# Flamingo block on one core: down weight read twice in the first up half, cosines stored two steps later

### Which function is being tuned?

```python
# attention-like mixing: per position, 3 cosine similarities of ctx with its neighbours
sim = stack([cos(ctx, shift_right(ctx)), cos(ctx, ctx), cos(ctx, shift_left(ctx))])
att = repeat(sim, C, axis=1)
x = x + tanh(g_xattn) * einsum('bit,oi->bot', unfold3(layernorm(x)) * att, w_xattn)
# feed-forward
h = layernorm(x)                                   # hidden 1024
shared = relu(h @ up_w) ** 2 @ down_w              # 1024 -> 2048 -> 1024
routed = ((h @ fc1_w) @ expert_w * sum(top2(h @ gate_w))) @ fc2_w
x = x + tanh(g_ffn) * (layernorm(shared + routed) * ln_gamma + ln_beta)
```

### Which lines change?

The first 14 chunks of the down weight are read a second time: first into rows of `hid` that the hidden values do not yet use, and squared from there; the read into `big` stays where it was, for the split. The squares then run over tiles 1 to 11 instead of 2 to 15, the sum is formed at tile 11 instead of 15, the scale at tile 14 instead of 16, and chunks 0 to 14 are split at tiles 15 to 19 (before: 0 to 8 at 17 to 19). GpSimd takes five chunks instead of four, three ahead of the first weighing and two behind it. The split of the expert product (`W2_SPLIT`) moves some tiles back. In the later blocks the cosines are stored behind the load of tile 18 instead of 16, and read back behind that of tile 19.

```diff
@@ -176,6 +176,8 @@
         e_in, f2_in, f1_in = sem("e_in"), sem("f2_in"), sem("f1_in")
         upraw_in = [sem(f"upraw_in{k}") for k in range(IT // 2)]
         dnraw_in = [sem(f"dnraw_in{k}") for k in range(IT)]
+
+        dnsq_in = [sem(f"dnsq_in{k}") for k in range(IT - 2)]
         x_in = [sem(f"x_in{k}") for k in range(BB - 1)]
         x_first_in = [sem(f"x_first_in{k}") for k in range(BB)]
         ctx_in = sem("ctx_in")
@@ -218,14 +220,16 @@
         r_half, nrm_half, fin_half = sem("r_half"), sem("nrm_half"), sem("fin_half")
 
         EARLY = NSLOT - NR
-        W2_SPLIT = {5: (0, 1), 6: (1, 2), 9: (2, 3), 11: (3, 4)}
-        DN_SQUARE = {t: (t - 2,) for t in range(2, IT)}
-        DN_SQUARE[5] += (IT - 2,)
-        DN_SQUARE[7] += (IT - 1,)
-        SCALE_T = 16
-        DN_SPLIT = {17: (0, 3), 18: (3, 6), 19: (6, 9)}
-        DN_LATE = range(9, IT)
-        DN_POOL = [5, 8, 11, 14]
+        W2_SPLIT = {8: (0, 1), 9: (1, 2), 12: (2, 3), 13: (3, 4)}
+
+        DN_SQUARE = {1: (0,), 2: (1,), 3: (2,), 4: (3, 14), 5: (4, 15), 6: (5, 6), 7: (7, 8), 8: (9,), 9: (10,),
+                     10: (11,), 11: (12, 13)}
+        SQUARED = [c for t in sorted(DN_SQUARE) for c in DN_SQUARE[t]]
+        DN_ROW = [2, 3, 4, 5, 6, 7, 2, 3, 4, 5, 6, 7, 4, 5]
+        SUM_T, SCALE_T = 11, 14
+        DN_SPLIT = {15: (0, 3), 16: (3, 6), 17: (6, 9), 18: (9, 12), 19: (12, 15)}
+        DN_LATE = range(15, IT)
+        DN_POOL = [1, 4, 7, 10, 13]
         DN_DVE = [c for c in range(IT) if c not in DN_POOL]
         SIM_T = (3, 6, 9, 12)
         COS_T = 13
@@ -256,6 +260,10 @@
 
         def b_of(m, j):
             return j % 2 if isinstance(m, int) and m == 0 else 0
+
+        def dn_first(c):
+
+            return hid[:, DN_ROW[c] * T:(DN_ROW[c] + 1) * T] if c < IT - 2 else dn_raw(c)
 
         def dn_raw(c):
 
@@ -324,17 +332,29 @@
             def load_dn(c):
                 sp.dma_start(dn_raw(c), w_down[P * c:P * c + P, :]).then_inc(dnraw_in[c], 16)
 
+            def load_dn_first(c):
+                if c >= 6:
+                    used = DN_ROW.index(DN_ROW[c]) if c < 12 else c - 4
+                    sp.wait_ge(dn_sq, SQUARED.index(used) + 1)
+                sp.dma_start(dn_first(c), w_down[P * c:P * c + P, :]).then_inc(dnsq_in[c], 16)
+
             def first_up_half():
                 sp.wait_ge(p_done, 2 * BB)
                 for c in (IT - 2, IT - 1):
                     load_dn(c)
+                sp.wait_ge(tr_done, 2 * BB)
+                sp.wait_ge(wx_rdy, 1)
+                sp.wait_ge(gate_w_rdy, 1)
+                for c in range(6):
+                    load_dn_first(c)
                 for it in range(IT):
                     sp.wait_ge(stg_rdy, it + 1)
                     store_tile(LT + it)
+                    if 5 <= it < 13:
+                        load_dn_first(it + 1)
                     if it >= 2:
                         load_dn(it - 2)
                     if it == 2:
-                        sp.wait_ge(tr_done, 2 * BB)
                         load_ctx(1, 0)
                         sp.wait_ge(w2_done, LT)
                         load_x(1, 0)
@@ -371,9 +391,10 @@
                         for j in range(1, BB):
                             if t == SIM_T[j] + 1:
                                 load_ctx(m, j)
-                        if t == COS_T + 3:
+                        if t == COS_T + 5:
                             store_sims(m)
-                            first_sims(m)
+                if phase_a:
+                    first_sims(m)
 
             def down_half(n, phase_a, first=False):
                 m = n + 1
@@ -551,10 +572,13 @@
                 for j in range(BB):
                     products(m, j)
                     if first:
-                        move_w2(*((0, 2), (2, 3), (3, 4), (4, 4))[j])
+                        move_w2(*((0, 0), (0, 0), (0, 2), (2, 4))[j])
+                if first:
+                    for c in DN_POOL[0:3]:
+                        dn_lo(c)
                 weigh(m, 0)
                 if first:
-                    for c in DN_POOL[0:2]:
+                    for c in DN_POOL[3:]:
                         dn_lo(c)
 
             def down_half(n, phase_a, first=False):
@@ -565,9 +589,6 @@
                     return
                 f_lo(m, 0)
                 for j in range(BB):
-                    if first and j == 0:
-                        for c in DN_POOL[2:]:
-                            dn_lo(c)
                     if j < BB - 1:
                         weigh(m, j + 1)
                     if first and j == 0:
@@ -687,9 +708,9 @@
                         for l in range(*W2_SPLIT.get(t, (0, 0))):
                             w2_split_hi(l)
                         for c in DN_SQUARE.get(t, ()):
-                            act.wait_ge(dnraw_in[c], 16)
-                            act.activation(psP[:, 0:2, :], dn_raw(c).rearrange("p (h t) -> p h t", h=2), ACT.Square,
-                                           accum_out=fro[:, LT + c:LT + c + 1])
+                            act.wait_ge(dnsq_in[c] if c < IT - 2 else dnraw_in[c], 16)
+                            act.activation(psP[:, 0:2, :], dn_first(c).rearrange("p (h t) -> p h t", h=2),
+                                           ACT.Square, accum_out=fro[:, LT + c:LT + c + 1])
                             act.drain().then_inc(dn_sq, 1)
                         for c in range(*DN_SPLIT.get(t, (0, 0))):
                             dn_split_hi(c)
@@ -708,6 +729,7 @@
 
             def dn_split_hi(c):
                 act.wait_ge(scale_rdy, 5)
+                act.wait_ge(dnraw_in[c], 16)
                 if c >= 2:
                     act.wait_ge(*dn_lo_done(c - 2))
                 act.activation(dn[:, c, HI, :], dn_raw(c), ACT.Copy, scale=wsc[:, WDN:WDN + 1])\
@@ -1085,7 +1107,7 @@
                         x_stats(m, 0)
                     if phase_a and t == COS_T + first:
                         cosines(m)
-                    if first and t == SCALE_T - 1:
+                    if first and t == SUM_T:
                         dve.wait_ge(dn_sq, IT)
                         norm_sum(WDN, LT, LT + IT)
                     if first and t == SCALE_T:
```

### Where does the old version spend its time?

How to read it: one execution, slowest core, us unless ns; L and a number is a source line. 1 busy time by engine, 2 the same in 40 slices (tenths; PEclk the granted TensorE clock), 3 DMA queues, 4 the chain that set the end, 5 groups by cost and what they waited for, 6 DMA issues and landing times.

```text
span 1045.1 us, 12359 instructions
## 1 busy us (share of the span) xinstructions
PE 960.3 (92%) x4562; PEld 444.2 (43%) x4562; DVE 476.9 (46%) x841; ACT 322.8 (31%) x441; POOL 337.3 (32%) x157
## 2 busy tenths in 40 slices
PE   2888899578899999979999999979999999999996
PEld 1346544233344444434444444434444444444442
DVE  6364776586455325416556225417556212221112
ACT  2557666353232212214323112213322112210001
POOL 3330123065946151124357151124457110001120
PEclk9899999799899999989999999989999999999998
DMA  8785674421241453233141563233142433300001
GB/s 349 226 294 197 239 266 170 123 74 48 81 121 41 139 208 107 100 103 102 61 121 42 142 207 107 90 114 102 61 121 61 121 121 101 101 1 1 21 21 40
DMA packets 61984, 123.95 MB, mean 119 GB/s; under 512 B 35042, under 2 KB 35170, under 8 KB 60642
## 3 DMA queue, kind: packets, MB, share of 16 engines
q1 hardware_dynamic: 61202, 120.50, 35.9%
q10 hardware_dynamic: 720, 2.62, 0.6%
HBM read 97.75 MB, written 19.07 MB: 112 GB/s over the span
## 4 chain that ended last, share of the span: by engine, by line
PE 73%; DVE 7%; issue 5%; DMA 4%; POOL 3%; ACT 3%; DVEq 2%; SPq 1%; POOLq 1%; ACTq 0%
PE psS L1315 28%; PE psS L1265 16%; PE psR L1265 15%; PE psR L1325 7%; PE psP L1233 4%; PE psP L1246 2%; DMA sim_scratch<-simo 1%; DMA ring<-pair_scratch 1%; SPq L300 1%; DVE s L886 1%; DMA g_col<-in_g_ffn 1%; POOL big L514 1%; DVE ring L1044 1%; PE psR L1371 1%; DVEq L1073 1%
## 5 line engine op out<-in xcount | busy, mean ns | idle before, releaser
L1315 PE MATMUL psS<-big,hid 128*128 128x512 f16 x1536 | 339.8, 382 | 9.9 <-ACT y L659 7.6
L1315 PEld LDWEIGHTS psS<-big,hid 128*128 128x128 f16 x1536 | 150.8, 99 | 194.4 <-ACT y L659 8.6
L1265 PE MATMUL psS<-xT,ring 128*128 128x512 f16 (+1 forms) x912 | 198.8, 379 | 15.1 <-DMA ring<-pair_scratch 13.0
L1265 PE MATMUL psR<-xT,ring 128*128 128x512 f16 (+1 forms) x912 | 190.0, 368 | 0.0
L1265 PEld LDWEIGHTS psS<-xT,ring 128*128 128x128 f16 x912 | 91.4, 101 | 119.4 <-issue 26.6
L1265 PEld LDWEIGHTS psR<-xT,ring 128*128 128x128 f16 x912 | 89.4, 98 | 97.5
L501 POOL TENSOR_TENSOR y<-y,lgb 128x1024 f32<-128x1024 f32 x15 | 39.2, 2614 | 254.6 <-ACT y L652 254.6
L1325 PE MATMUL psR<-w,lgb 128*128 128x512 f16 x384 | 85.5, 379 | 0.0
L1008 DVE SCALAR_TENSOR_TENSOR y<-psR,rw,y 128x1024 f32<-128x1024 f32 x15 | 19.2, 1282 | 139.6 <-PE psR L1325 139.6
L491 POOL TENSOR_TENSOR ring<-f_buf,ring 128x1024 f32<-128x1024 f32 x18 | 39.2, 2176 | 95.7 <-ACT f_buf L620 62.6
L1082 DVE TENSOR_TENSOR hid<-sim_side,hid 128x512 f16<-128x512 f32 x64 | 48.6, 760 | 39.5 <-ACT hid L680 39.5
(11 more groups left out here) (200 smaller groups left out, 1001.9 us busy)
## 6 DMA issues: line engine op xcount, KB each, us to landing
ring<-pair_scratch SPq DMA_DIRECT2D x60, 512.0 KB, 3.5
ring<-sim_scratch SPq DMA_DIRECT2D x18, 504.0 KB
big<-in_w_up SPq DMA_DIRECT2D x8, 1024.0 KB, 10.8
out_rows<-y SPq DMA_DIRECT2D x15, 512.0 KB, 3.0
big<-in_w_down SPq DMA_DIRECT2D x14, 512.0 KB, 5.4
scr<-in_ctx SPq DMA_DIRECT2D x12, 576.0 KB, 3.9
pair_scratch<-ring SPq DMA_DIRECT2D x12, 512.0 KB, 4.3
sim_side<-sim_scratch SPq DMA_DIRECT2D x11, 504.0 KB
```

The costliest lines, as they stand in the source:

```text
L1265: mm = pe.matmul(up_bank[t % NR][:, cols], rows[:, a, k, :], xT[:, k, b, cols], start=(k == 0 and a == 0 and b == 0), stop=(k == KB - 1 an ...
L1315: mm = pe.matmul(psS[:, HALF * h:HALF * h + HALF], hT[:, i, a, P * j:P * j + P], dn[:, i, b, HALF * h:HALF * h + HALF], start=(i == 0 and ...
```

### How fast was the old version?

| | |
|---|---|
| median of 3 runs | 1048.23 us (1045.12 to 1048.9) |
| profiled execution, its own time | 1046.91 us |
| its span in the profile | 1045.1 us |
| TensorE (PE) busy | 960.3 us, 92% |
| VectorE (DVE) busy | 476.9 us, 46% |
| GpSimd (POOL) busy | 337.3 us, 32% |
| ScalarE (ACT) busy | 322.8 us, 31% |
| read from HBM, written | 97.75 MB, 19.07 MB |

### Faster or slower?

Run time went down by 2.4%.

| | before | changed |
|---|---|---|
| median | 1047.27 us (4 runs, 1045.12 to 1048.9) | 1022.35 us (4 runs, 1020.98 to 1023.04) |
| ratio, 95% interval | | 0.976 (0.9736 to 0.9784) |
| profiled execution, its span | 1046.91 us, 1045.1 us | 1020.98 us, 1019.2 us |
| TensorE busy | 960.3 us, 92% | 948.0 us, 93% |
| read from HBM | 97.75 MB | 105.09 MB |

About 25 us less; the prediction said 1008 us, 40 less. The page of the changed kernel, in 40 slices of the span as before: the first block's notch (slices 8 to 11 of before, 5788) is shorter but deeper (slices 9 and 10, 46), and the dips to 7 in the loops (slices 18 and 27 of before) are gone.

A forecast was written before the change was run, and what follows sets the result against it. The prediction took TensorE, busy 92% of the span, to bound the kernel: 1048 less 23 us (first block) and 19 us (loops) gives 1006, with a little for new waits 1008 us, range 995 to 1027.

The forecast's parts named there:

- 19 from the loops: Later blocks' loops: two 6.5 us waits for a ring tile and the slow tile after each go, worth 2 x 9.5 us.
- a little for new waits: Whole kernel: an allowance that moves the sum of 1006 us to the forecast 1008 us.
- the load's place in the queue: Loops: the ring tile was issued behind the wait for the cosines and their loads; 6.5 us lost, twice.
- the store's new place hardly delays the weighing: Loops: the cosines' store was itself waiting for VectorE, so storing it later hardly delays it; no separate size.
- I expect 23 of the 31 us: First block, first full-width tile to down half's second sequence: about 31 us of 147 lost; the change wins back 23.
- the 11.5 us wait: First block: one TensorE wait for the sum of down's squares, 11.5 of the 31 us lost; norm formed four tiles earlier.
- The 7.35 us wait for ScalarE's eviction: First block: TensorE waits 7.35 us behind the late pair splits; one chunk of pairs instead of seven left for down half.
- VectorE is the new limit: 72 us busy: First block: VectorE, 72 us busy over three stretches, must fit about three more chunks of pairs into a shorter half.
- The way to slower that was named: Extra 7.3 MB of reads delay squares, stores and tiles by 20 us, late cosines eat loop's gain: near 1057 us; slower 0.04.

### Why the kernel became faster, and by less than forecast

Forecast were 1008 us (995 to 1027), as 23 us from the first block and 19 from the loops less a little for new waits; measured were 1022.35 against 1047.27 us. Direction and range held; the first block's term did not. The total stayed inside because the range was wide enough to take the loss of most of that term.

**The main cause: the loop's ring tiles no longer queue behind the cosines.** In the later blocks the up weight streams through a ring of four buffers, a tile each. The prediction said that two waits of 6.5 us for a ring tile, and the slow tile behind each, were worth 19 us. They were worth 17.3: from the second block's first tile to the last block's, the trace went from 468.1 to 450.8 us, and with this part of the change alone it took 450.8 us too, the kernel 1026.9 instead of 1048.5 us. One engine issues all these transfers in order. In the kernel before it reached the cosines' store after the load of tile 16 and then waited 10.9 us for VectorE to have them (the issuing queue's waits between 350 and 600 us: line, releaser, us in total, times, longest):

```profile
SPq L294 <- DVEq L913: 10.9, 1, 10.9
```

The chain of waits of the kernel before shows the rest (start us, us, what): the store's round trip to memory, the read back's issues up to 445, and only then the load of tile 17, for which TensorE stood still; it was issued at once with those of tiles 18 and 19 and took 6.98 us, where a ring load takes 3.5 us in the median. The tile behind the gap then ran 8.30 us.

```profile
438.12 2.69 DMA sim_scratch<-simo
...
445.47 6.98 DMA ring<-pair_scratch
...
452.57 8.30 PE psS L1265 x24
```

The window of that tile in the kernel before (length, busy us of the five engines, granted clock, DMA share, GB/s): the clock averages 0.63, between the levels of 1.2 and 2.4 GHz, and is back at 1.00 in the next stretch. So a gap of 6.4 us cost about 9.5, and without the gap the tile takes 5.2 us again.

```profile
452.50:460.70 8.20, 8.13 (x24) 3.11 (x25) 0.00 (x0) 0.00 (x0) 5.55 (x3) 0.63 0.17 66
461.00:470.00 9.00, 9.00 (x44) 4.02 (x43) 2.77 (x4) 2.36 (x4) 0.00 (x0) 1.00 0.00 0
```

The prediction named the load's place in the queue, and that holds: with the cosines' store two tiles later and their read back directly behind it, ahead of tile 19, the kernel took 1029.7 us and the loops 451.0, so reading back ahead of tile 19 or behind it made no difference there. Which of the two mattered at the old place, the store that waits or the read back, was not tried apart. The rows suggest both together: the store's last transfer was issued by 438.7 us, and a load of tile 17 issued then would by the 3.5 to 7.0 us above have landed at 442.2 to 445.7 us (an estimate), just ahead of 446 us, when TensorE was ready for it. That the store's new place hardly delays the weighing, GpSimd's products with the cosines, held as well: the attention that follows the first loop waits 0.32 us, as it did before.

**The step that failed: "I expect 23 of the 31 us" of the first block.** Between the two points that the forecast counted, the first full-width tile and the down half's second sequence, 147.2 us became 142.3: 4.9 us, so that with the matmuls priced at 114 us, as in the forecast, some 26 of the 31 us were still lost. Up to the second block's first tile it is 7.5 us; the first block's part alone took 6.1 us off the kernel, and the whole change is 4.5 us under the loop's part alone. The first half of the forecast came true. The sum of squares was formed in time, the 11.5 us wait for it and the slow tile behind it went, and the up half became 14.4 us shorter. The 7.35 us wait for ScalarE's eviction went too. But the down half took 6.8 us more, because the splits did not disappear; they moved to a place where the next block's first attention stands behind them. (A split turns a chunk, 128 rows of the down weight, into a float16 high part, made by ScalarE, and a low part, made by VectorE or GpSimd.) That attention needs pairs which ScalarE and VectorE make, in program order, after all the splits of tiles 15 to 19. It started at 237.08 us before and at 238.31 us after, although TensorE was ready 18.4 us earlier. This wait, the 5.75 us ahead of the down half and the down half's first 48 matmuls at a lower granted clock (12.24 instead of 10.52 us) are the 26 us still lost. The 5.75 us have the same source: the down half begins behind the hidden row of tile 17, which VectorE, held up by the splits, finished at 207.59 us, and TensorE started at 207.69.

**What set that pace was not VectorE's busy time**, as the prediction had it ("VectorE is the new limit: 72 us busy"), but the handoffs of a tile step and the collisions with GpSimd. VectorE's timeline of the changed kernel (start us, us, engine, line, operation, operands, count, idle before and releaser), one tile step: the square of tile 16, its low part, the low splits of chunks 3 and 5, then the square of tile 17 and its low part:

```profile
197.31 0.68 DVE L1093 SCALAR_TENSOR_TENSOR sim_side<-psS,sim_side 128x512 f32<-128x512 f32 x1
198.81 0.69 DVE L1104 TENSOR_TENSOR hid<-sim_side,hid 128x512 f16<-128x512 f32 x1 [0.82 <-ACT hid L701]
199.85 1.28 DVE L1060 SCALAR_TENSOR_TENSOR big<-big,wsc 128x1024 f16<-128x1024 f32 x1 [0.35 <-ACT big L735]
202.43 3.04 DVE L1060 SCALAR_TENSOR_TENSOR big<-big,wsc 128x1024 f16<-128x1024 f32 x1 [1.30 <-ACT big L735]
205.40 0.68 DVE L1093 SCALAR_TENSOR_TENSOR sim_side<-psS,sim_side 128x512 f32<-128x512 f32 x1
206.90 0.69 DVE L1104 TENSOR_TENSOR hid<-sim_side,hid 128x512 f16<-128x512 f32 x1 [0.82 <-ACT hid L701]
```

The step, from square to square, takes 8.09 us where TensorE's tile takes 5.2. Two splits of the same shape take 1.28 and 3.04 us; the second began while GpSimd ran its own split, the first line of GpSimd's timeline here, and ended 1.07 us after it. Further on GpSimd's three products of the weighing stand ahead of its chunk 10:

```profile
202.28 2.12 POOL L535 TENSOR_TENSOR big<-big 128x1024 f16<-128x1024 f32 x1 [0.15 <-issue]
...
210.70 3.09 POOL L535 TENSOR_TENSOR big<-big 128x1024 f16<-128x1024 f32 x1 [0.49 <-issue]
213.76 2.44 POOL L512 TENSOR_TENSOR scr<-f_buf,scr 128x1024 f32<-128x1024 f32 x1
216.16 3.34 POOL L512 TENSOR_TENSOR sides<-f_buf,sides 128x1024 f32<-128x1024 f32 x1
219.46 3.32 POOL L512 TENSOR_TENSOR y<-f_buf,y 128x1024 f32<-128x1024 f32 x1
222.76 1.55 POOL L533 TENSOR_SCALAR big<-big,wsc 128x1024 f32<-128x1024 f32 x1
224.46 2.12 POOL L535 TENSOR_TENSOR big<-big 128x1024 f16<-128x1024 f32 x1
```

ScalarE's high split of chunk 12 overwrites chunk 10 and so waits 4.72 us for it:

```profile
226.70 2.19 ACT L735 ACTIVATE big<-big,wsc 128x1024 f16<-128x1024 f32 x2 [4.72 <-POOL big L535]
```

With all low splits on VectorE the step fell to 6.33 us, TensorE's wait from 18.4 to 12.0 us and the kernel from 1022.4 to 1013.3 us, although VectorE did more. So a third of the 18.4 us came of GpSimd's share in the splits; how much of that was collisions and how much waiting for GpSimd's queue was not tried apart. The remaining 12 us I read as the splits still standing ahead of the attention's pairs at 6.3 us a tile, with one collision with the weighing left; that was not tried by itself.

The Trainium skill, "SBUF — State Buffer", section "Who interferes with whom", says that a VectorE instruction with two inputs in SBUF contends with a GpSimd instruction that reads SBUF, over a port pair that is held as an exclusive lock, and that issue order decides who blocks. The trace agrees: VectorE's two-input split, begun 0.15 us after GpSimd's, went from 1.28 to 3.04 us and ended 1.07 us after it; where VectorE's began first, at 210.52 us, it took 1.28 us, and GpSimd's at 210.70 took 3.09 instead of 2.12.

**The way to slower that was named did not come.** The prediction priced the second read of the down weight, 7.3 MB, at up to 20 us. In the first 32 us of the up half's full-width tiles the DMA engines went from 0.75 to 0.97 busy (276 to 367 GB/s), and the median landing of a store from the ring to `pair_scratch` went from 4.3 to 7.3 us, but TensorE was busy for 32.00 of the 32.00 us, and its wait for the sum of squares was gone. The read was hidden.

### What carries over to other kernels?

A queue that issues in order should not stand at a wait while later transfers in it have a deadline: here 17 us came from putting two ring loads ahead of a store that waited for its data and of the read back behind it. Moving preparatory work earlier pays only to the next thing that is queued behind it on the same engines; look for what program order puts after the new place, and price a step by its handoffs, not by the busy time of one engine. Giving a second engine a share of the work can cost more than it takes over: here five of sixteen chunks on GpSimd made the kernel 9 us slower by the medians, 6.5 by the profiled spans, than all of them on VectorE.

### What did the runs show that was not expected?

VectorE instructions of one shape took 1.28 us, and up to 3.04 us when begun while GpSimd was at a tensor operation, and GpSimd's products in the weighing take 3.3 instead of 2.0 to 2.4 us in the same overlap. The first block's length differed by up to about 4 us between kernels whose first block has the same instructions (its down half ended at 357.9 us in the kernel before, and at 353.1 and 356.8 us in the two kernels that differ from it in the loop alone), so a difference of that size in one trace of this block says little. That the first block's part gains something rests on the runs: 1042.4 against 1048.5 us without the loop's part, 1022.4 against 1026.9 with it.
